# Last-stage projections as three products of rounded parts, and whole weightings in every second unit

## What was changed

Each of the four projections is made as high x high, high x low and low x high of operands split into a rounded part (f32r) and its remainder. The remainder overwrites the fp32 source in place. The q and k weights come in by pair of heads through two slots and are split on GpSimd between units. Normalisation of the second image moves to GpSimd, inside the units of the first. Rounded copies of the attention output and of the output weights are made on ScalarE, their remainders on GpSimd. The final addition takes two VectorE instructions instead of one. Both halves of a weighting now run in one unit, every second one.

```diff
-                    for ci in range(CC):
-                        mm = nc.tensor.matmul(banks[i % 4], lhs(ci), rhs(ci), start=(ci == 0), stop=(ci == CC - 1))
+                        for k, (x, w) in enumerate(((x_h, vw_h), (x_h, vpw_r), (x_l, vw_h))):
+                            mm = nc.tensor.matmul(banks[i % 4], x, w[:, ci, :], start=(ci == 0 and k == 0),
+                                                  stop=(ci == CC - 1 and k == 2))
...
+                    for k in range(3):
+                        for ci in range(CC):
+                            if first and k != 1:
+                                pe.wait_ge(xg_ready if k == 0 else xg_rest_ready, CC * b + ci + 1)
+                            x = xs_r[:, ci, b, tokens] if k == 2 else xg[:, ci, tokens]
+                            mm = nc.tensor.matmul(made_in(c, t), wqk_r[:, c % 2, int(k == 1), ci, outs], x,
+                                                  start=(k == 0 and ci == 0), stop=(k == 2 and ci == CC - 1))
...
-                        if v >= 5:
-                            weighted(b, (v - 5) // 2, 1 - v % 2)
+                        if v >= 5 and v % 2 == 1:
+                            weighted(b, (v - 5) // 2, 0)
+                            weighted(b, (v - 5) // 2, 1)
...
+                    for cc in range(CC):
+                        dve.wait_ge(xg_ready, CC * b + cc + 1)
+                        nc.vector.tensor_tensor(xs_r[:, cc, b, :], xs[:, cc, b, :], xg[:, cc, :].bitcast(fp32),
+                                                ALU.subtract).then_inc(xg_rest_ready, 1)
...
-                        dve.sem_inc(out_ready, 1)
+                        nc.vector.tensor_tensor(xs[:, oc, b, cols], xs[:, oc, b, cols], xg[:, oc, cols].bitcast(fp32),
+                                                ALU.add).then_inc(out_ready, 1)
...
+                def split_wqk(c):
+                    if c >= 2:
+                        pool.wait_ge(wqk_in, 32 * (c - 1))
+                        pool.wait_ge(made, 4 * (c - 1))
+                    raw = wqk[:, c % 2, 1, :, :]
+                    nc.gpsimd.tensor_copy(wqk_r[:, c % 2, 0, :, :], raw).then_inc(wqk_rounded, 1)
+                    pool.wait_ge(wqk_rounded, c + 1)
+                    nc.gpsimd.tensor_tensor(wqk_r[:, c % 2, 1, :, :], raw, wqk_r[:, c % 2, 0, :, :].bitcast(fp32), ALU.subtract).then_inc(wqk_ready, 1)
...
                     nc.gpsimd.tensor_scalar(pr[:, u % 4, :], pr[:, u % 4, :], rinv[:, u % 4:u % 4 + 1],
                                             1.0, ALU.mult, ALU.mult).then_inc(probs_ready, 1)
+                    if b == 0 and 4 <= v < 4 + CC:
+                        cc = v - 4
+                        nc.gpsimd.tensor_scalar(xs[:, cc, 1, :], xs[:, cc, 1, :], gsc[:, cc, 1:2], gbi[:, cc, 1:2],
+                                                ALU.mult, ALU.add).then_inc(xn_second, 1)
+                    if v == 3:
+                        split_wqk(b * HP + 2)
+                    if v % 16 == 13 and v // 16 < HP - 1 and b * HP + v // 16 + 3 < B * HP:
+                        split_wqk(b * HP + v // 16 + 3)
```

More of the change, by code:

```diff
@@ L72, in sem, with sb_and_rounded @@
             return ctx.enter_context(nc.semaphore(name))
-        xs = sb(outer, "xs", [P, CC, B, T])
-        ao = sb(outer, "ao", [P, NCH, T])
+        def sb_and_rounded(ctx, name, shape):
+            with nc.sbuf_tensor(name + "_r", shape, f32r) as rounded_name:
+                pass
+            return sb(ctx, name, shape), rounded_name
+        xs, xs_r = sb_and_rounded(outer, "xs", [P, CC, B, T])
+        ao, ao_r = sb_and_rounded(outer, "ao", [P, NCH, T])
         small = sb(outer, "small", [P, SMALL])
@@ L87, in deformable_then_attention @@
         ident = co("ident")
-        ow = sb(outer, "ow", [P, CC, C])
+        ow, ow_r = sb_and_rounded(outer, "ow", [P, CC, C])
         ow_in = sem(outer, "ow_in")
@@ L851, in _, with load_wqk @@
                                                 ).then_inc(x_ready, 1)
-        qkw = ao[:, 0:CC, :]
-        vpw = ao[:, CC:CC + 2, :].rearrange("p a (b c) -> p (a b) c", c=C)
-        pw = ow
+        wqk, wqk_r = (x[:, 0:CC, :].rearrange("p a t -> p (a t)").rearrange("p (s k c o) -> p s k c o", s=2, k=2, c=CC)
+                      for x in (ao, ao_r))
+        vpw, vpw_r = (x[:, CC:CC + 2, :].rearrange("p a (b c) -> p (a b) c", c=C) for x in (ao, ao_r))
+        pw, pw_r = ow, ow_r
+        def load_wqk(sp, c, landed):
+            hp = c % CC
+            for qk in range(2):
+                sp.dma_start(wqk[:, c % 2, 1, :, qk * P:(qk + 1) * P], qkw_d[:, :, qk * C + hp * P:qk * C + (hp + 1) * P]
+                             ).then_inc(landed, 16)
         aw_in = sem(outer, "aw_in")
@@ L904, in _ @@
                         sp.wait_ge(sum_ready, D0)
-                        sp.dma_start(qkw, qkw_d).then_inc(aw_in, 16)
+                        load_wqk(sp, 0, aw_in)
+                        load_wqk(sp, 1, aw_in)
                         sp.dma_start(vpw, vpw_d).then_inc(aw_in, 16)
@@ L1086, in deformable_then_attention @@
         with ExitStack() as d:
-            att = sb(d, "att", [P, CC, T])
-            xg = sb(d, "xg", [P, CC, T])
-            qhl = sb(d, "qhl", [P, 2, 2, T], f32r)
+            att, att_r = sb_and_rounded(d, "att", [P, CC, T])
+            xg = sb(d, "xg", [P, CC, T], f32r)
+            qhl_raw, qhl = sb_and_rounded(d, "qhl", [P, 2, 2, T])
             khh = sb(d, "khh", [P, 2, 2, T], f32r)
@@ L1095, in deformable_then_attention @@
             va = sb(d, "va", [P, 8, C])
-            pr = sb(d, "pr", [P, 4, T])
+            pr, pr_r = sb_and_rounded(d, "pr", [P, 4, T])
+            vw_raw, vw_h = (x[:, 0:2, :].rearrange("p a (b c) -> p (a b) c", c=C) for x in (pr, pr_r))
+            pw_raw, pw_h = (x[:, 0, :, :].rearrange("p a (b c) -> p (a b) c", c=C) for x in (qhl_raw, qhl))
+            att_h = [x[:, 0, i, :] for x in (khh, kll) for i in range(2)]
             ptr = (ao[:, CC + 2:CC + 4, :].rearrange("p a (b c) -> p a b c", c=P), sb(d, "ptr", [P, 2, 8, P]))
@@ L1122, in deformable_then_attention @@
             gn_ready = sem(d, "gn_ready")
+            xn_first = sem(d, "xn_first")
+            xn_second = sem(d, "xn_second")
             xg_ready = sem(d, "xg_ready")
-            xg_ready_too = sem(d, "xg_ready_too")
+            xg_rest_ready = sem(d, "xg_rest_ready")
+            wqk_in = sem(d, "wqk_in")
+            wqk_rounded = sem(d, "wqk_rounded")
+            wqk_ready = sem(d, "wqk_ready")
+            vw_again = sem(d, "vw_again")
+            vw_rounded = sem(d, "vw_rounded")
+            vw_rest_ready = sem(d, "vw_rest_ready")
+            pw_again = sem(d, "pw_again")
+            pw_rounded = sem(d, "pw_rounded")
+            pw_rest_ready = sem(d, "pw_rest_ready")
+            att_rounded = sem(d, "att_rounded")
+            att_rest_ready = sem(d, "att_rest_ready")
+            last_rest_ready = sem(d, "last_rest_ready")
             projected = sem(d, "projected")
@@ L1162, in _ @@
                             sp.dma_start(kll[other, c % 2, hh, :].bitcast(fp32), kll[mine, c % 2, hh, :].bitcast(fp32)).then_inc(halves_copied, 16)
+                        if c + 2 < B * HP:
+                            sp.wait_ge(made, 4 * (c + 1))
+                            load_wqk(sp, c + 2, wqk_in)
+                    if b == 0:
+                        sp.wait_ge(half_turned, 2 * (UN2 - 2))
+                        sp.dma_start(vw_raw, vpw_d).then_inc(vw_again, 16)
+                    else:
+                        sp.wait_ge(qk_done, b * UN2 + UN2 - 2 * TT)
+                        sp.dma_start(pw_raw, pw_d).then_inc(pw_again, 16)
                     for i in range(8):
@@ L1177, in _, with values_of, out_of @@
                                  ).then_inc(gn_averaged, 1)
-                pe.wait_ge(aw_in, 48)
-                def project(b, i, lhs, rhs):
+                def values_of(b, i):
                     n = 2 * VT * b + i
+                    if i == 0:
+                        pe.wait_ge(vw_rounded, b + 1)
+                        pe.wait_ge(vw_rest_ready, 1)
                     if n >= 4:
                         pe.wait_ge(projection_used, n - 3)
+                    tokens = slice(i * P, (i + 1) * P)
                     for ci in range(CC):
-                        mm = nc.tensor.matmul(banks[i % 4], lhs(ci), rhs(ci), start=(ci == 0), stop=(ci == CC - 1))
+                        x_h, x_l = xg[:, ci, tokens], xs_r[:, ci, b, tokens]
+                        for k, (x, w) in enumerate(((x_h, vw_h), (x_h, vpw_r), (x_l, vw_h))):
+                            mm = nc.tensor.matmul(banks[i % 4], x, w[:, ci, :], start=(ci == 0 and k == 0),
+                                                  stop=(ci == CC - 1 and k == 2))
+                    mm.then_inc(projected, 1)
+                def out_of(b, i):
+                    n = 2 * VT * b + VT + i
+                    oc, th = i // 2, i % 2
+                    pe.wait_ge(projection_used, n - 3)
```

(127 more changed lines are left out.)

## The program it belongs to

```python
xn = (xg - mean) * rsqrt(var + EPS)            # 32 groups of 16 channels
xn = xn.reshape(b, c, T) * gn_w[None, :, None] + gn_b[None, :, None]
qkv = einsum('oc,bct->bot', qkv_w, xn) + qkv_b[None, :, None]
q, k, v = split(qkv.reshape(b * N_HEADS, 3 * ch, T), 3, axis=1)
weight = softmax(einsum('bct,bcs->bts', q * scale, k * scale), axis=-1)
a = einsum('bts,bcs->bct', weight, v).reshape(b, c, T)
hout = einsum('oc,bct->bot', proj_w, a) + proj_b[None, :, None]
return (xn + hout).reshape(b, c, h, w)
```

## Where the time went without the edit

| | |
|---|---|
| Time, median of 3 | 3388.75 us (3388.34 to 3388.87) |
| Profiled execution | 3388.56 us, span 3386.8 us, granted clock 0.993 |
| Last stage begins | about 2763 us into the span |
| TensorE busy over the span | 3314.3 us (98%) |
| VectorE, ScalarE, GpSimd busy | 75%, 63%, 22% |
| Maximum of a unit, VectorE, 128x1024 | 1222 ns, x128 |
| Exponential of a unit, ScalarE, 128x1024 | 1112 ns, and 199 ns for its sum, x128 |
| Copy of half a turn, ScalarE / VectorE | about 600 / 691 ns |
| TensorE's longest kind of wait in the last stage | 4.4 us in two waits, turn for a VectorE copy |

### Its profile

One profiled execution on the slowest core, in us unless ns is written; L12 is line 12 of the kernel. 1 busy time (PEld: TensorE's weight loads), 2 busy tenths in 40 slices (PEclk: granted clock), 3 DMA queues, 4 the chain that ended last, 5 costly groups with the idle time before them and its releaser, 6 DMA issues. The chain is left out here.

```text
span 3386.8 us, 51067 instructions
## 1 busy us (share of the span) xinstructions
PE 3314.3 (98%) x18742; PEld 2015.7 (60%) x18742; DVE 2530.6 (75%) x3107; ACT 2131.9 (63%) x2821; POOL 745.5 (22%) x691
## 2 busy tenths in 40 slices
PE   6999999999999999999999999999999999999999
PEld 3555555555555555555555555554688866674676
DVE  6788888888888888888888888887533345663664
ACT  5677777777777777777777777775222224551553
POOL 1222222222222222222222222222011102230232
PEclk8999999999999999999999999999999999999999
DMA  2000000000000000000000000000100000001010
GB/s 83 6 2 1 2 2 1 2 1 2 2 1 2 1 2 2 1 2 1 2 2 1 2 1 2 1 1 20 68 25 25 13 17 22 20 20 44 20 38 26
DMA packets 24949, 40.90 MB, mean 12 GB/s; under 512 B 12049, under 2 KB 16657, under 8 KB 23697
## 3 DMA queue, kind: packets, MB, share of 16 engines
q1 hardware_dynamic: 24720, 37.80, 3.9%
HBM read 20.62 MB, written 4.59 MB: 7 GB/s over the span
## 5 line engine op out<-in xcount | busy, mean ns | idle before, releaser
L767 DVE SCALAR_TENSOR_TENSOR h1l<-p,h1h 128x1024 fp32r<-128x1024 f32 x1024 | 1205.3, 1218 | 269.4 <-ACT h1h L696 269.1
L696 ACT ACTIVATE h1h<-p 128x1024 fp32r<-128x1024 f32 x1024 | 995.0, 1023 | 494.5 <-PE p L602 494.3
L848 POOL TENSOR_TENSOR xr<-col_x,col_y 128x512 bf16<-128x512 bf16 x512 | 533.9, 1043 | 1773.7 <-PE p L602 1701.7
L614 PE MATMUL ring<-h1h,w2h 128*128 128x512 f32 x2048 | 861.9, 421 | 0.4 <-ACT h L702 0.4
L616 PE MATMUL ring<-h1h,w2l 128*128 128x512 f32 x2048 | 801.4, 391 | 0.0
L615 PE MATMUL ring<-h1l,w2h 128*128 128x512 f32 x2048 | 800.7, 391 | 0.0
L775 DVE TENSOR_SCALAR h<-ring,small 128x512 f32<-128x512 f32 x1024 | 717.8, 741 | 27.6 <-PE ring L616 27.6
L702 ACT ACTIVATE h<-ring,small 128x512 f32<-128x512 f32 x1024 | 704.7, 690 | 20.6 <-PE ring L616 18.0
L614 PEld LDWEIGHTS ring<-h1h,w2h 128*128 128x128 f32 x2048 | 384.0, 188 | 493.2 <-issue 428.3
L626 PE MATMUL sim<-h,small 128*32 128x512 f32 x4096 | 545.5, 605 | 0.0
L616 PEld LDWEIGHTS ring<-h1h,w2l 128*128 128x128 f32 x2048 | 384.8, 188 | 88.6
(11 more groups left out here) (173 smaller groups left out, 2734.8 us busy)
## 6 DMA issues: line engine op xcount, KB each, us to landing
raw<-in_w SPq DMA_DIRECT2D x16, 512.0 KB, 4.5
xs<-in_x SPq DMA_DIRECT2D x4, 1024.0 KB, 9.1
qhl<-qlo SPq DMA_DIRECT2D x16, 256.0 KB, 4.0
khh<-khh SPq DMA_DIRECT2D x16, 256.0 KB, 4.5
kll<-kll SPq DMA_DIRECT2D x16, 256.0 KB, 5.0
out<-xs SPq DMA_DIRECT2D x16, 256.0 KB, 2.0
ao<-in_qkw SPq DMA_DIRECT2D x1, 2048.0 KB, 8.1
ow<-in_ow SPq DMA_DIRECT2D x1, 1024.0 KB, 14.3
```

Source lines behind the costliest of these rows:

```text
L614: nc.tensor.matmul(o, w2h[:, :], h1h[:, u, cols], start=True, stop=False)
L696: nc.scalar.activation(h1h[:, 2 * (s % 2) + jb, :], p1[:, jb, :], ACT.Relu).then_inc(hi_done, 1)
L767: nc.vector.scalar_tensor_tensor(out=h1l[:, u, :], in0=p1[:, jb, :], scalar=0.0, in1=h1h[:, u, :].bitcast(fp32), op0=ALU.max, op1=ALU.subt ...
L848: nc.gpsimd.tensor_tensor(xr[:, s % 2, :, :], col_x[:, r % 2, m, :][:, None, :].to_broadcast([P, HH // 2, WW]), col_y[:, r % 2, m, :][:, : ...
```

## On the chip

The edit hardly moved the run time (-0.49%).

The changed kernel takes 3372.26 us (median of 4 runs, 3371.72 to 3373.06) against 3388.72 us of the kernel before: 16.5 us less, ratio 0.9951 with a 95% interval of 0.9939 to 0.9963. 3349 us had been forecast, in a range from 3334 to 3366. The profiled execution took 3373.06 us, with a span of 3371.3 us at a granted clock of 0.989.

The account below looks back on a forecast made before the run. TensorE was taken to bound the last stage, so shorter projections shorten the end almost one for one. Products 45 plus weighting 9 minus 14 given back made 40 us less: 3349 us, range 3334 to 3366.

Parts of the forecast that it names:

- The products: Last stage's 64 projection groups: twelve rounded matmuls take 2.75 us against 3.45 a group, 0.7 less each, 45 us less.
- The start of image 0: Last stage, image 0: the first q group also waits for four remainders on VectorE, 2 us more.
- Whole weightings: Units of the last stage: changing between full and half-width products once a pair saves perhaps 0.15 us on 64 pairs, about 9.
- GpSimd's splits between units: Last stage: weight splits of some 4 us delay the next scaling; turn waits perhaps 1.5 us, six times, 9 us more.
- Image 1's start: Last stage, image 1: the first q group also waits for four remainders on VectorE, 4 us more.
- the second addition at the end: End of the kernel: the second final addition adds 0.7 us.
- Starting the output projection before the last remainder: End of each image in the last stage: this earlier start saves about 1 us an image.
- The way to slower: Last stage: alternating short and long units make scores wait for ScalarE, 0.8 us in each of 64 pairs; 3409 us, chance 0.04.

## Looking back

### Why the prediction was right in its direction and wrong in its size

The kernel became 16.5 us faster because each of its 64 projection groups takes 0.65 us less (an output group 2.79 instead of 3.45), 42 us in all, and some 8 us come from shorter pairs of units (a unit is one head and 128 tokens, 64 to an image). About 35 us came back. The largest part, about 12 us, is a longer start of the last stage, and 9.4 us of it are GpSimd's new work holding up VectorE. The forecast had 40 us less, with 14 us given back.

**The products (forecast 45 us less).** Right. Eight value groups went from 28.5 to 23.3 us, eight output groups from 27.6 to 22.3, a pair of units with a q or k group in it from 9.39 to 8.74 (with half weightings kept). That is 0.65 us a group, so 42 for 64; the forecast had 0.70.

**The start of image 0 (forecast 2 us more).** This is the step that failed most. Only the wait of the first q group for four remainders on VectorE was priced, and the splits of GpSimd were priced only where they lie between units. But GpSimd also does two splits and a larger one for the value weights, 13 us of work, right at the start, beside VectorE's normalisation. VectorE's eight-column steps with both operands in SBUF then took up to 3.21 us instead of 0.17, each until a GpSimd instruction ended. Scale and bias came after 10.8 instead of 3.9 us, the first q product 9.7 us later. The first four groups then took 15.3 us, as in the kernel before, when 2.6 less was due: the first of them took 6.8, at half clock and with waits for rounding. Together that is 12.3 us. With GpSimd's first splits moved ahead of the stage and the third behind the remainders, the steps took 0.17 us, the first q product came 8.8 us sooner after the stage's start and the first score 9.4 us sooner. The whole took 3365.16 us, ratio 0.9929 instead of 0.9951. So 9.4 of the 12.3 us are shown to be GpSimd's; the 2.9 us that stay are near the 2 us forecast. The Trainium skill has it on "SBUF — State Buffer", section "Who interferes with whom": a VectorE instruction with two SBUF inputs contends with a GpSimd instruction that reads SBUF, and the loser is blocked, not throttled. By that rule, 1.52, 1.80 and 3.21 us are what was left of the GpSimd instructions then running, and the trace agrees: their ends lie within 0.03 us of each other.

**Whole weightings (forecast 9 us less).** The size was right for a pair, 0.14 us of 5.94, for half of the reason given. Only the way from weighting back to turn is saved, 0.15 us. From scores to the next fp32 product 1.1 us pass whether that is a weighting or a turn. The Trainium skill says on "TensorEngine Tiling (Array Packing)", section "Key Properties", that a change of tiling mode drains TensorE. The 0.15 us agree with that from half width back to full; the gap behind scores stays without such a change, so in the other direction no run here shows a cost.

The second step that failed was to add this gain to the rest as if it cost nothing. The short unit of 1.94 us leaves less room than 2.97. A split after unit 13 cost 1.64 us at turn, four times, and the copies on ScalarE 0.6 us, six times. At each image's end no weighting is left between the last two turns, which wait 0.87 us each, for a VectorE copy and for GpSimd's scaling. With half weightings and all else kept the split cost 0.45 us and the copies nothing, and the kernel was 3.8 us shorter from first q product to end, 0.8 in the units and 2.8 at the ends of the images. Its time, 3368.56 us, cannot be told from that of the changed kernel by the intervals alone; with the start mended too the kernel took 3359.41 us, 12.5 us below the changed kernel beside it, close to the two gains together (8.8 and 3.8). Alone on the kernel before, whole weightings took 3386.53 against 3389.12 us, not a difference that can be told: half-clock stretches and the images' ends took the pairs' gain back. So in this kernel this part gains nothing, and by the traces it loses.

**GpSimd's splits between units (forecast 9 us more).** Near: four times 1.64, 6.6 us. Two further splits, behind unit 3, cost at most 0.4 us: with a group of q products in it, unit 4 of image 0 went from 7.11 to 6.86 us where 6.46 was due.

**Not in the forecast at all:** ScalarE's copies, 3.6 us, won back unit by unit with the copies behind the exponential (that kernel took 3365.04 us); a wait of about 1 us in unit 61 of each image for VectorE's remainder, 1.9 us; two stretches of half clock in units 2 and 4 of image 1, 3.2 us. 1.5 us lie ahead of the stage, where four traces of kernels with the same code there start it between 2761.4 and 2764.4 us.

**The small terms.** Image 1's start was forecast at 4 us and cost 3.6; the second addition at the end was forecast at 0.7. From image 1's first output product to the end of the span 26.4 us pass instead of 31.1, 4.6 less where eight groups save 5.2, so about 0.6. Starting the output projection before the last remainder was forecast to save 1 us an image; with half weightings it saved 0.7, from 10.85 to 10.1 or 10.2 us between the last unit and the first output product. With whole weightings that stretch took 11.55 us, 0.7 more than before.

**The way to slower.** Scores falling behind the exponential in every pair did not come about: the wait came only in the six units with copies.

The losses are, in us: 12.3 and 3.6 at the images' starts, 6.6 and 0.4 by the splits, 3.6 by the copies, 1.9 in units 61, 3.2 at half clock, 1.4 at the images' ends, 0.6 behind the last output group and 1.5 ahead of the stage, 35.1 in all. With 41.6 us for the products and 15.5 us measured between the spans, 9.0 us are left for the weighting's shorter pairs; 58 of them at 0.14 us are 8.1, and about 1 us is not accounted for.

### What to carry to other kernels

When a change hands work to GpSimd, ask not only whether GpSimd has the time, but which VectorE instructions with two SBUF operands run beside it: a 0.17 us step on a serial chain waited here for what was left of a GpSimd instruction, up to 3.2 us. Two gains need not add: a schedule that makes every second unit short spends the slack that the other part's added work was to hide in, so price added work against the shortest unit of the new rhythm, and look at the loop's end, where the work that filled a wait may be gone. Put copies that nobody waits for behind the instruction that somebody does.

### What the hardware showed beyond expectation

Four short VectorE steps beside GpSimd took 7.3 us in all instead of 0.7 (1.52, 1.80, 3.21 and 0.75 against 0.17 us each), and the four normalisations of 128x1024 behind them 5.08 instead of 2.98 us.

Single stretches of 3.4 us at half TensorE clock cost 1.2 to 1.7 us each in a unit full of products. They showed in the first units of an image, where TensorE had just waited about 2 us for exponential or copies, in every changed trace and not in the kernel before, whose waits there are about the same; with whole weightings alone on the kernel before, one also lay at the end of an image. Which kernels got one, two, three or four of them in these units followed nothing that was tried here. That stays open, and differences of 3 us between these kernels should be read unit by unit.
